# A macaron block on one core: nine shared units in the rank, five at the FFN's head, the bias split in the front

## The diff under test

Three things change, all in the first front, rank and FFN.

- Two units stay in the front (four before), nine go to the rank (twelve before) and five to the head of the FFN (none before). In the rank the six units ahead of group 0 remain, and one unit stands between groups where two stood. In the FFN TensorE computes its five units before its first turn, in the banks that later hold turned products and outputs; ScalarE keeps them before its first copy; VectorE waits for them before it multiplies the first shared step, TensorE before it first reuses the banks.
- The biases are loaded in the front, behind x and ahead of the rank's constants (they were loaded in the rank, behind the experts' weights).
- The five operations of the split move from the FFN's start to the front, one each behind the statistics of steps 3 to 7; the first waits for the biases. SP stores the three parts behind its last store of normalised rows.

```diff
-FRONT_UNITS, UNITS = 4, 2 * SEQ_TILES
+FRONT_UNITS, RANK_UNITS, UNITS = 2, 11, 2 * SEQ_TILES
...
     for j in range(2, SEQ_TILES):                                   # load_first
         sp.dma_start(core.x[:, :, j, :], x_steps[j]).then_inc(core.x_loaded[j], 16)
+    for k, name in enumerate(("bq", "bk", "bv", "bg", "bo")):
+        sp.dma_start(core.bias_row[:, k * D:(k + 1) * D], w[name].rearrange("(a n) -> a n", a=1)
+                     ).then_inc(core.bias_loaded, 16)
+    sp.dma_start(core.bias_row[:, 5 * D:], w["b2"].rearrange("(a e) n -> a (e n)", a=1)).then_inc(core.bias_loaded, 16)
     sp.dma_start(core.const16[:], w["const16"]).then_inc(core.rank_loaded, 16)
...
+            if load:                                                # ffn_front, SP, behind the last store
+                sp.wait_ge(bias_split, 1)
+                for k in range(3):
+                    sp.dma_start(core.bias3[k:k + 1, :], bias_parts[:, k, :]).then_inc(bias_stored, 16)
+                sp.wait_ge(bias_stored, 16 * 3)
...
+            def split_bias(j):
+
+                if j == 3:
+                    vec.wait_ge(core.bias_loaded, 16 * 6)
+                    link(nc.vector.tensor_copy(bias_parts[:, 0, :], core.bias_row[:]))
+                if j == 4:
+                    link(nc.vector.tensor_tensor(rest[:], core.bias_row[:], bias_parts[:, 0, :], ALU.subtract))
+                if j == 5:
+                    link(nc.vector.tensor_copy(bias_parts[:, 1, :], rest[:]))
+                if j == 6:
+                    link(nc.vector.tensor_tensor(rest[:], rest[:], bias_parts[:, 1, :], ALU.subtract))
+                if j == 7:
+                    nc.vector.tensor_copy(bias_parts[:, 2, :], rest[:]).then_inc(bias_split, 1)
+
             for j in range(S):
                 measure(j)
+                if load:
+                    split_bias(j)
...
-                for n in range(FRONT_UNITS, UNITS if shared else 0):        # rank, ScalarE
+                for n in range(FRONT_UNITS, RANK_UNITS if shared else 0):
...
                 if g < groups - 1:                                  # rank, TensorE
-                    shared_units(FRONT_UNITS + 6 + 2 * g, FRONT_UNITS + 8 + 2 * g)
+                    shared_units(FRONT_UNITS + 6 + g, FRONT_UNITS + 7 + g)
...
+        units = SharedUnits(s, *shared, banks=(ht_ps, out_ps)) if shared else None       # ffn_experts
...
             expert = {}                                             # TensorE
+            for n in range(RANK_UNITS, UNITS if shared else 0):
+                units.product(nc, pe, core, n, RANK_UNITS)
...
                     pe.wait_ge(hid_ready, q + 1)
+                    if shared and q == 0:
+                        pe.wait_ge(units.kept, UNITS - RANK_UNITS)
...
+            for n in range(RANK_UNITS, UNITS if shared else 0):     # ScalarE
+                units.keep(nc, act, n, RANK_UNITS)
...
+                    if i == 1:                                      # VectorE, before the first shared multiply
+                        vec.wait_ge(units.kept, UNITS - RANK_UNITS)
```

More of the change, by code:

```diff
@@ L203, in load_rest @@
         sp.dma_start(dst, src).then_inc(core.experts_loaded, 16)
[L204 to L207, removed]
     for dst, src in (
@@ L347, with __init__ @@
 class SharedUnits:
-    def __init__(self, s, gate, up):
+    def __init__(self, s, gate, up, banks=None):
         self.gate, self.up = gate, up
-        self.gate_ps = [s.ps(f"gate_ps{k}") for k in range(2)]
-        self.up_ps = [s.ps(f"up_ps{k}") for k in range(2)]
+        self.gate_ps, self.up_ps = banks or [[s.ps(f"{name}_ps{k}") for k in range(2)] for name in ("gate", "up")]
         self.gate_done, self.up_done, self.kept = s.sem("unit_gate_done"), s.sem("unit_up_done"), s.sem("unit_kept")
@@ L405, in ffn_front @@
         back = PairRows(s, *combine, depth=4) if combine else None
+        if load:
+            rest = s.sb("rest", [1, BIAS_COLS])
+            bias_parts = s.sb("bias_parts", [1, 3, BIAS_COLS], BF16)
+            bias_split, bias_stored = s.sem("bias_split"), s.sem("bias_stored")
         rows = core.norm_rows.rearrange("(b j p) d -> j p b d", p=P, j=S)
@@ L703, in _, with ffn_experts @@
                 if g < groups - 1:
-                    shared_units(FRONT_UNITS + 6 + 2 * g, FRONT_UNITS + 8 + 2 * g)
-def ffn_experts(nc, core, tag, prepare=False, shared=None, load=None):
+                    shared_units(FRONT_UNITS + 6 + g, FRONT_UNITS + 7 + g)
+def ffn_experts(nc, core, tag, shared=None, load=None):
     ring = 4
@@ L733, in ffn_experts @@
         shared_ready, shared_done, x_updated = s.sem("shared_ready"), s.sem("shared_done"), s.sem("x_updated")
+        units = SharedUnits(s, *shared, banks=(ht_ps, out_ps)) if shared else None
         stores = core.ffn_out_rows.rearrange("(a p) d -> p a d", p=P)
-        if prepare:
-            rest = s.sb("rest", [1, BIAS_COLS])
-            bias_parts = s.sb("bias_parts", [1, 3, BIAS_COLS], BF16)
-            split_step, bias_split, bias_stored = s.sem("split_step"), s.sem("bias_split"), s.sem("bias_stored")
         @block.gpsimd
@@ L873, in _ @@
         def _(sp):
-            if prepare:
-                sp.wait_ge(bias_split, 1)
-                for k in range(3):
-                    sp.dma_start(core.bias3[k:k + 1, :], bias_parts[:, k, :]).then_inc(bias_stored, 16)
-                sp.wait_ge(bias_stored, 16 * 3)
             for q in range(PAIRS):
@@ L1684, in build @@
             rank(nc, core, "rank1", core.pick, FFN_EXPERTS, 2 * PAIRS, load=lambda sp: load_rest(sp, core, w), shared=shared)
-            ffn_experts(nc, core, "ffn1", prepare=True, shared=shared, load=lambda sp, j: load_moe(sp, core, w, j))
+            ffn_experts(nc, core, "ffn1", shared=shared, load=lambda sp, j: load_moe(sp, core, w, j))
         free_semaphores(nc)
```

9 lines of the change are left out of this document (1 added, 8 removed).

## The program it belongs to

```python
x = x + 0.5 * _L0_ffn_ref(_layernorm(x), router_w, gate_up_w, down_w, shared_gate_w, shared_up_w, shared_down_w)
x = x + _L0_attn_ref(_layernorm(x), norm1, norm2, Wq, bq, ..., Wo, bo, router_W, router_b, W1, b1, W2, b2)
x = x + 0.5 * _L0_ffn_ref(_layernorm(x), ...)

def _L0_ffn_ref(x, ...):                 # 16 experts of 128, top 2
    top_vals, top_idx = jax.lax.top_k(x @ router_w.T, 2)
    gates = jax.nn.sigmoid(top_vals)
    moe = sum over the two choices of gate * ((silu(gate_part) * up_part) @ down_w[expert])
    shared = (silu(x @ shared_gate_w.T) * (x @ shared_up_w.T)) @ shared_down_w.T
    return moe + shared
```

## The kernel as it stood

| | us |
|---|---|
| runs | 788.38, 792.88, 796.8; median 792.88 |
| the profiled execution | 786.03 |
| its span, first to last instruction | 784.2 |
| busy in the span: PE, DVE, ACT, POOL | 545.8, 369.0, 267.9, 415.7 |
| mean granted clock of TensorE | 0.829 |

### Its profile

How to read it: one execution, slowest core, us unless ns; L and a number is a source line. 1 busy time by engine, 2 the same in 40 slices (tenths; PEclk the granted TensorE clock), 3 DMA queues, 4 the chain that set the end, 5 groups by cost and what they waited for, 6 DMA issues and landing times. The chain is left out here.

```text
span 784.2 us, 10211 instructions
## 1 busy us (share of the span) xinstructions
PE 545.8 (70%) x2934; PEld 409.9 (52%) x2934; DVE 369.0 (47%) x1046; ACT 267.9 (34%) x665; POOL 415.7 (53%) x461
## 2 busy tenths in 40 slices
PE   4984989975059999984169999343227888778660
PEld 4732778854025677763147777243225666645340
DVE  5575344421146999756712212195662333225442
ACT  5652344432123557643024324053104444321100
POOL 5114777750778684101077776252127777537775
PEclk9997899997555999995569989755558999998885
DMA  7160355572111120134011222361003343622222
GB/s 214 55 178 19 107 147 147 151 125 60 42 45 45 28 68 28 34 115 134 0 51 48 51 55 47 96 189 44 14 10 81 104 107 104 84 62 81 81 79 65
DMA packets 81488, 62.64 MB, mean 80 GB/s; under 512 B 9270, under 2 KB 73915, under 8 KB 81436
## 3 DMA queue, kind: packets, MB, share of 16 engines
q1 hardware_dynamic: 69724, 37.98, 16.6%
q0 software_dynamic: 11712, 24.01, 14.2%
HBM read 36.39 MB, written 25.56 MB: 79 GB/s over the span
## 5 line engine op out<-in xcount | busy, mean ns | idle before, releaser
L754 POOL DMA_INDIRECT ffn_rows<-norm_rows,core_gather_id x158 | 154.4, 977 | 81.4 <-issue 39.6
L781 PE MATMUL ffn_gu_ps<-core_gate_up,ffn_rows_t 128*128 x316 | 92.6, 417 | 28.7 <-ACT ffn_rows_t L817 16.3
L852 DVE TENSOR_TENSOR ffn_hid<-ffn_gate,ffn_gu_ps 128x256 f32<-128x256 f32 x80 | 33.4, 418 | 150.0 <-ACT ffn_gate L824 149.8
L286 POOL DMA_INDIRECT attn_back<-ffn_out_rows,core_back_slot x64 | 64.1, 1002 | 40.3 <-POOLq L165 22.0
L781 PEld LDWEIGHTS ffn_gu_ps<-core_gate_up,ffn_rows_t 128*128 128x128 f32 x316 | 56.1, 198 | 50.2 <-issue 45.3
L286 POOL DMA_INDIRECT last_back<-ffn_out_rows,core_back_slot x64 | 60.4, 944 | 35.4 <-issue 19.2
L824 ACT ACTIVATE ffn_gate<-ffn_gu_ps 128x256 f32<-128x256 f32 x80 | 30.5, 381 | 83.8 <-PE ffn_gu_ps L781 83.7
L1494 ACT ACTIVATE moe_hid<-moe_hid_ps,core_b 128x320 f32<-128x320 f32 x64 | 33.4, 527 | 53.8 <-PE moe_hid_ps L1467 53.3
L1423 POOL DMA_INDIRECT moe_rows<-moe_rows,core_gather_id x40 | 38.4, 959 | 24.8 <-SPq L1400 12.9
L1433 POOL DMA_INDIRECT moe_pairs<-moe_out,core_scatter_id x40 | 39.0, 975 | 20.2 <-issue 11.3
L512 PE MATMUL front_t<-core_const,front_norm 128*128 128x128 f32 x64 | 17.7, 432 | 45.8 <-ACT front_norm L447 45.8
(11 more groups left out here) (196 smaller groups left out, 1146.3 us busy)
## 6 DMA issues: line engine op xcount, KB each, us to landing
ffn_out_rows<-ffn_out SPq DMA_DIRECT2D x78, 128.0 KB
norm_rows<-front_norm SPq DMA_DIRECT2D x16, 256.0 KB, 2.3
core_moe_w<-in_w SPq DMA_DIRECT2D x8, 512.0 KB
moe_pairs<-core_zero SPq DMA_DIRECT2D x4, 1024.0 KB
front_pair<-moe_pairs SPq DMA_DIRECT2D x8, 512.0 KB, 4.5
ffn_rows<-norm_rows,core_gather_id POOLq DMA_INDIRECT x158, 3.0
core_x<-in_x SPq DMA_DIRECT2D x8, 256.0 KB, 4.9
core_gate_up<-in_gate_up SPq DMA_DIRECT2D x1, 2048.0 KB, 8.3
```

Of the source, the lines that this page charges most:

```text
L286: pool.indirect_dma_start(out=self.got[j % self.depth][:, k, b, :], out_offset=None, in_=self.rows, in_offset=bass.IndirectOffsetOnAxis(ap ...
L754: pool.indirect_dma_start(out=rows[i % ring][:, h, :], out_offset=None, in_=core.norm_rows, in_offset=bass.IndirectOffsetOnAxis(ap=core.ga ...
L781: last = nc.tensor.matmul(gu_ps[q % 2][:, h, :], rows_t[q % 2][:, h * P:(h + 1) * P], core.gate_up[:, expert[2 * q + h], :], start=True, s ...
L852: nc.vector.tensor_tensor(hid[q % 2][:, 0:width(q), :], gate[q % 2][:, 0:width(q), :], gu_ps[q % 2][:, 0:width(q), FFN_HID:], ALU.mult).th ...
```

## A guess before measuring

TensorE's own order was taken to bound the first FFN, and its shared units the rank's second half. Front + 0.4, rank - 4.5 and head - 2.6 gave - 6.7 us: 786 us against a median of 792.88, range 779 to 792.

## Measured

Run time went down by 1.1%.

The changed kernel took 785.56 us in the median of 20 runs (779.23 to 791.33), the kernel before 793.75 us in 20 runs beside them: a ratio of 0.9889, with a 95% interval from 0.9867 to 0.9911. Two later comparisons gave 0.9900 (0.9867 to 0.9933) and 0.9887 (0.9849 to 0.9925). Forecast were 786 us, and a chance of 0.59 for a change within 1%, 0.35 for a larger gain. The ratio stands at 1.1%, a little beyond that border, and its interval reaches to both sides of it.

What follows compares the result with a forecast made beforehand.

Steps and rivals of the forecast that it cites:

- Front, + 0.4 forecast: First front: two units fewer save 3.4 us, but the split delays step 7 by 3.8; ends 0.4 us later.
- rival A: Front costs nothing: biases early, GpSimd not held; sum - 10.5 us, so 782.4 us; chance 0.21.
- The hold on GpSimd: Front: GpSimd operations held until the split's VectorE operation ends; sum - 6.7 us with it, - 10.5 without.
- Rank, - 4.5 forecast: First rank: one unit between groups lets VectorE set the pace; indices 4.5 us sooner, bound 2.6.
- rival B: Clock drops at a seam: rank gains 2.6 us, head 0.6 to 2.6; sum about - 3.7, so 789; chance 0.13.
- Head, - 2.6 forecast: First FFN's head: five units keep TensorE's clock high; turn 4 at G + 17.7, not 20.3 (G: indices' end); 2.6 us saved.
- Between them PE's own order sets the pace, so a gain at the head stays until the tail: First FFN between head and tail: TensorE's order sets the pace, so the head's 2.6 us reach its end.
- the split's removal itself frees nothing further here: First FFN's head: no extra gain from moving the split, as TensorE, not gathers, sets the pace after pair 2.
- The walk through the loop: FFN's head, estimated at high clock: pair 0's gate and up end 12.0 us behind the indices, turn 4 at 17.7.
- Sum, - 6.7 forecast: All three stages: + 0.4 - 4.5 - 2.6 = - 6.7 us.
- D: TensorE stays at the low clock through the whole rank; sum about + 11 us, so 804; chance 0.06.
- C: FFN's tail: pair 37's 4.55 us gather wait vanishes (- 11.3, 781.6 us) or doubles (- 2.1, 790.8); chance 0.08.

Runs made afterwards that it cites:

- after2: The changed kernel, unchanged, profiled a second time and timed again; ratio to the kernel before 0.9900.
- one_input: Against the changed kernel, each of the split's five operations replaced by a one-input sum over a row; attention at 186.91 us, no ratio.
- split_mid: Against the changed kernel, split spread over VectorE's iterations 6 to 22 of the first FFN, biases loaded in the rank; ratio to before 0.9882.
- head_slow: Against the changed kernel, four unread products (3.4 us) added on TensorE ahead of the FFN head's five units; attention at 190.96 us, no ratio.
- wide2: Second profile: changed kernel's units, but biases loaded in the rank as 13 partitions of 128 and split at the FFN's head; ratio to before 0.9847.
- both: Against the changed kernel, split inside the FFN as in split_mid, and two of five head units placed behind the first two turns; ratio to before 0.9899.

## Review

### Why the prediction came out, and where it was wrong

The time was right to 0.6 us, in part by luck: up to the attention 5.0 us were gained and not 6.7, and the rest of the about 8 us by which the medians differ lies behind the attention, where nothing was changed. One of the three terms was reasoned wrongly.

**Front, + 0.4 forecast.** + 0.24 in the first profile (41.14 against 40.90), + 0.7 in the means (41.30 against 40.62). The biases were put at 13.4 and came at 13.26, 13.85 and 14.02. Step 7 was put at 28.5 and normalised at 28.29, 28.89 and 29.04. The hold on GpSimd, the choice on which rival A hung, is shown: 1.70 us beside a subtraction, 0.23 beside a reduction of the same length. (The Trainium skill, SBUF — State Buffer, section Who interferes with whom, has it so: two inputs contend, a reduction never does. The trace agrees, 1.70 against 0.23.) The hold by casts, for which no row of before spoke, is shown as well (1.79 against 1.04). The two units fewer were priced at 3.4 and are worth 3.0 in the mean of the five profiles that have two units in the front and no split there.

**Rank, - 4.5 forecast.** - 4.49 in the first pair of profiles, - 3.9 and - 4.4 in the other two. In the first and third profile the clock stayed high, and the last group ran right behind its one-hots. In after2 rival B's drop came: the rank's first unit took 3.37 us (44.15 to 47.52) in place of 1.72, one of the signs that the prediction had named for being wrong. It cost 0.6 us and not the 1.9 of its bound, since only that unit was slow. Of the 11 profiles with two units in the front it came in five (after2, one_input, split_mid, head_slow, wide2), of the three with four units in none.

**Head, - 2.6 forecast.** Here the argument failed, in the sentence "Between them PE's own order sets the pace, so a gain at the head stays until the tail". I had read the earlier trace rows as PE busy 96.58 of 125.50 against GpSimd's 79.67, and left out that 79 gathers stand 0.30 us apart, another 23 us: from its first to its last gather GpSimd had no other pause, so it was the full one. (The Trainium skill, Perfetto Trace Analysis, section What "DMA-bound" means, names the issuing engine's sequencer, its track solid with DMA slices, as one of the things that a kernel can be bound by. The row of 79 gathers agrees only if the 0.30 us between them are counted in.) With it fell "the split's removal itself frees nothing further here". The removal is this term: three gathers take 3.10 us in place of 5.74, and the last gather comes at +101.68 in place of +103.58 (the other 0.7 us went to later gathers, which VectorE's multiplications held longer than before). TensorE's five units with high clock, which were to bring 2.6, brought turn 4 forward by 0.6 to 1.4 and the end by nothing that shows. The walk through the loop was short here too: even with the clock high, TensorE waited 0.83 and 1.33 us for ScalarE's copies, and gate and up of pair 0 began where they were to end, 12.0 us behind the indices. From the indices to the attention the FFN became 1.4 us shorter (125.19 against 126.56): the term was sized too large by 1.2. The profiles of the two kernels just touch (124.59 to 126.00 against 125.94 and 127.17); clear of their spread is only the last gather, 2.1 us earlier.

**Sum, - 6.7 forecast.** - 5.6 at the attention in the first pair of profiles; - 5.0 in the means (188.68 against 193.66), which is 0.7 - 4.3 - 1.4. The medians of the times say about - 8. The 3 us between them are not placed: the stretch behind the attention was not shorter in the three profiles of the changed kernel (596.4, 603.5, 595.4) than in the two of before (590.9, 596.2), and with its spread five profiles can't tell.

**The rivals.** A and D did not come, and B came in part, as said. C, the wait for pair 37's rows, stayed and moves by itself: 4.55 and 4.10 us before, 3.07, 5.82 and 4.07 after. Its second gather starts at 161.06 in the changed kernel and it is turned 10 us later, beside a load of the second mixture's weights issued at 160.48. That load may hold the rows: in 13 of the 14 profiles it is issued ahead of pair 37's second gather, and pair 37 is waited for. In head_slow alone it is issued behind it (164.18 against 163.57), pair 37 is turned without a wait to speak of, and pair 38 comes late (the trace puts its wait down to ScalarE's copy, but the weight load beside it waited 3.9 us for the gather):

```profile
164.18 0.47 SPq L228 DMA_DIRECT2D core_moe_w<-in_w  x1
...
170.06 0.44 PE L789 MATMUL ffn_t_ps<-core_const,ffn_rows 128*128 128x128 f32 x2
...
177.26 0.66 PE L789 MATMUL ffn_t_ps<-core_const,ffn_rows 128*128 128x128 f32 x2 [3.76 <-ACT ffn_rows_t L840]
```

No run moves the load by itself, so this is not shown.

### What to carry to other kernels

Before a gain on the busiest engine is carried to a stage's end, add the fixed pauses between its neighbours' instructions to their busy time: the engine that issues one transfer per tile may be the full one. Then ask of every VectorE operation that casts or has two inputs which GpSimd operation starts beside it, because here that one paid for the whole rest of it. And before such an operation is moved, look whether it can be spread over partitions: 1 x 1664 took 1.0 to 1.9 us, 13 x 128 takes 0.2 to 0.3, and at the FFN's head, the one place that was tried, it then held no gather.

### What the hardware showed that I had not expected

Beside an operation with two inputs a gather is held only if it starts under it: two begun so ended 0.82 us after it (at 95.18 and 96.97 in "both"), while one begun 0.12 us ahead of a multiplication of 1.22 us took its usual 0.95 (76.98 in the changed kernel). In the 14 profiles 100 multiplications began during a gather that was not held already, and none of these gathers took more than 0.95. A cast is another matter: the gather of the earlier trace rows, held by a subtraction up to 73.64, would by these 0.82 us have ended at 74.46, but a cast began at 73.67, and the gather ended at 74.80, 0.12 us after the cast. The clock at the first FFN's head fell in one execution of the same program and not in another (2.07 us against 1.13 for one product), behind gaps of 0.83 and 1.34 us in the one and 0.83 and 1.33 in the other. And 600 us of unchanged code differ by up to 12 us from one execution to the next, more than the whole effect that was to be explained.
